# Attention weights through an SBUF ring, and the first layer norm on VectorE

## The chip, the cores and the metric

The kernel runs on one core of one Trainium2 chip. The metric is the device time of one execution in microseconds; lower is better. Three executions of the kernel before took 649.86, 651.52 and 653.16 us, median 651.52 us.

## What is computed

The input x is four sequences of 2048 tokens with 256 features. An attention layer with sign queries and keys and a sigmoid in place of a softmax is followed by a layer norm, a mixture of 32 experts with one expert per token, and a second layer norm.

```python
bq, bk, bv = sign(bv_q), sign(bv_k), sign(bv_v)
Q, K, V = sign(x * bq), sign(x * bk), x * bv
scores = einsum('btd,bsd->bts', Q, K) * d ** -0.5      # causal
attn = sigmoid(scores * 4.0)                           # zero above the diagonal
x = layernorm(x + einsum('bts,bsd->btd', attn, V))

top1 = argmax(softmax(x @ w_router)); gate = its probability
# each expert takes its first C = 320 tokens, in token order; y = w_down(silu(g) * u)
x = layernorm(x + where(accepted, y * gate, 0.0))
```

## The kernel before

The program is written engine by engine, and each engine runs its instructions in the order of the code. Semaphores are the only ties between engines. There are two phases: attention with routing, and the experts, which the change leaves as they are but for the name of one buffer.

**Attention.** A batch (one sequence) is cut into four groups of 512 query rows, g = 0 to 3, and group g attends to 4g + 4 blocks of 128 keys. So a batch has 40 steps, k = 0 to 39; group 0 owns steps 0 to 3, group 1 steps 4 to 11, group 2 steps 12 to 23 and group 3 steps 24 to 39. The last four steps of a group are on the diagonal and have 4, 3, 2 and 1 tiles of 128 queries, the others have 4. Batches 1 and 2 are the body of a loop, batches 0 and 3 are written out.

At each step TensorE first makes the scores of step k + 4 (`scores`, two matmuls of up to 512 columns into one of SB = 4 PSUM banks) and then multiplies the weights of step k with the values (`values`, three fp32r matmuls for each query tile: high times high, high times low, low times high). Between the two, ScalarE makes the sigmoid twice (`weights`): once rounded into the ring `hl_ring[:, 0]`, once in full in place in the PSUM bank. VectorE then subtracts (`low`): the PSUM bank minus the rounded half gives `hl_ring[:, 1]`. `scores` of step k + 4 waits until `low` of step k is done, since it overwrites the same bank; `values` of step k waits for it too.

**The rest of the attention phase** is hung onto these steps by tables that name, for each group, the step behind which a piece of work stands in its engine's order:

- SUM: VectorE adds attention output and x (`residual`, two adds of 128x512 for a group, L946). TensorE may not start the next group's `values` before, since they write the same banks.
- STATS: VectorE's row statistics (L953, L961). GpSimd then makes the reciprocal deviation (`rstd`), eight small instructions, among them two `pow`.
- NORM: ScalarE normalises a tile of 128x256 into `xrow` (`normalise`, L579), four tiles for a group.
- TURN, COPY, ROUTE: TensorE transposes the tiles (L767), ScalarE copies the result (L586), TensorE makes the router's logits (L775).
- PICK, COUNT, PLACE, EXPS, GATE: VectorE picks the expert (L971 to L983), TensorE counts tokens per expert (L785), VectorE works out the slot (`place`, L991 to L1006, seven instructions) and the gate (L1013 to L1021).
- SIGN, PREP, QUERY, KEY, VHIGH: signs, transposed queries, keys and rounded values of groups to come.

GpSimd has, besides `rstd`, three large elementwise instructions for each group, 128x1024 with two SBUF inputs: `values_signed` (L356), `values_low` (L363) and `rows_alone` (L394). For each group it also issues four indirect DMAs (`scatter`, L408), which put the rows into the expert buffer in DRAM. Its order in a batch starts with `rstd` of the last group of the batch before, ahead of which stands `values_low` of group 1.

**Experts.** For each of 32 experts TensorE transposes the rows, multiplies with gate, up and down weights in three fp32r parts; `a_buf` holds the activations there.

## Time and profile before

| | |
|---|---|
| median of three executions | 651.52 us |
| profiled execution | 649.86 us |
| its span | 648.0 us |
| TensorE busy | 593.9 us, 92% |
| VectorE busy | 422.0 us, 65% |
| ScalarE busy | 384.5 us, 59% |
| GpSimd busy | 395.9 us, 61% |
| share of TensorE in the chain that ended last | 78% |

The span is the time from the first to the last instruction in the trace; 1.9 us of the execution lie outside it. The attention phase fills some 14 to 350 us of the span, the hand-over to the experts (last group's routing, last scatter, first load) some 350 to 378 us, and the experts 378 us to the end. A matmul's end is modelled in this profile and matmuls overlap, so TensorE's busy share is not its share of peak; its idle time is what tells of waits.

### The profile page before, as it was taken

To read this page: it belongs to the slowest core of one execution; us is meant where nothing else is said; L and a number is where in the kernel's file an instruction comes from. 1 tells how busy PE (TensorE), PEld (TensorE's weight loads), DVE (VectorE), ACT (ScalarE), POOL (GpSimd) and SP (SyncE) were. 2 spreads that over 40 slices of the span, in tenths; PEclk is the share of its full clock that TensorE was granted. 3 is DMA by queue.
4 is the path that set the end of the run, shared out by engine and by line. 5 is a ranking of instruction groups with operands and counts; after the bars stand their busy time and mean duration, and the time that the engine had idled before them with its cause. 6 is when DMAs were issued, how large, how long until landed. Compare 5 with 4: busy or idle time off the path is not lost.

```text
span 648.0 us, 14613 instructions
## 1 busy us (share of the span) xinstructions
PE 593.9 (92%) x4214; PEld 503.8 (78%) x4214; DVE 422.0 (65%) x1012; ACT 384.5 (59%) x742; POOL 395.9 (61%) x579
## 2 busy tenths in 40 slices
PE   5999999799988999988997889999999999999960
PEld 4899988699877899887986557877888878778840
DVE  1557785978665777857776216677777666777740
ACT  4978777668768587785862324555545555554420
POOL 3564867477566578565764313666666666677772
PEclk9999999899989999999999699999999999999995
DMA  8982212221202222061110133655555565555300
GB/s 262 350 281 92 99 43 66 75 75 63 86 31 65 94 97 90 25 221 68 62 51 19 41 92 105 180 182 182 166 157 168 162 195 179 182 185 170 113 32 18
DMA packets 68205, 78.10 MB, mean 121 GB/s; under 512 B 7934, under 2 KB 59374, under 8 KB 68160
## 3 DMA queue, kind: packets, MB, share of 16 engines
q1 hardware_dynamic: 60992, 63.26, 31.9%
q0 software_dynamic: 7168, 14.30, 6.1%
q8 instruction: 21, 0.34, 0.2%
q14 instruction: 24, 0.20, 0.1%
HBM read 44.29 MB, written 37.90 MB: 127 GB/s over the span
## 4 chain that ended last, share of the span: by engine, by line
PE 78%; DVE 7%; issue 5%; POOL 3%; ACT 2%; DMA 2%; SPq 0%; DVEq 0%; POOLq 0%; ACTq 0%
PE ps L887 13%; PE ps L748 9%; PE ps L749 9%; PE ps L750 8%; PE ps L726 8%; PE ps L872 6%; PE ps L874 6%; PE ps L873 6%; PE ps L856 5%; PE ps L775 4%; PE ps L767 2%; POOL out_dram L489 2%; DVE hot L983 1%; PE ps L759 1%; DVE cand L978 1%
## 5 line engine op out<-in xcount | busy, mean ns | idle before, releaser
L748 PE MATMUL ps<-v_hl,hl_ring 128*128 128x256 f32 x544 | 178.0, 327 | 9.3 <-DVE xs L946 9.3
L749 PE MATMUL ps<-v_hl,hl_ring 128*128 128x256 f32 x544 | 154.5, 284 | 0.0
L750 PE MATMUL ps<-v_hl,hl_ring 128*128 128x256 f32 x544 | 154.2, 283 | 0.0
L489 POOL DMA_INDIRECT out_dram<-alone,ids x96 | 108.1, 1126 | 55.3 <-ACT alone L675 20.4
L748 PEld LDWEIGHTS ps<-v_hl,hl_ring 128*128 128x128 f32 x544 | 104.6, 192 | 25.0 <-DVE xs L946 10.7
L939 DVE TENSOR_TENSOR hl_ring<-ps,hl_ring 128x512 fp32r<-128x512 f32 (+3 forms) x160 | 93.0, 604 | 41.6 <-ACT ps L571 30.2
L569 ACT ACTIVATE hl_ring<-ps 128x512 fp32r<-128x512 f32 (+3 forms) x160 | 85.2, 532 | 55.7 <-PE ps L726 32.6
L408 POOL DMA_INDIRECT expert_rows<-xrow,slot x64 | 65.3, 1020 | 78.0 <-DVE xrow L1021 32.1
L749 PEld LDWEIGHTS ps<-v_hl,hl_ring 128*128 128x128 f32 x544 | 104.7, 192 | 2.5
L750 PEld LDWEIGHTS ps<-v_hl,hl_ring 128*128 128x128 f32 x544 | 104.2, 192 | 0.0
L887 PE MATMUL ps<-xall,a_buf 128*128 128x256 f32 (+1 forms) x384 | 95.9, 392 | 1.0 <-DVE a_buf L1100 1.0
L726 PE MATMUL ps<-q_t,k_t 128*128 128x512 bf16 (+3 forms) x320 | 87.7, 357 | 0.8 <-DVE hl_ring L939 0.8
L666 ACT ACTIVATE a_buf<-ps 128x320 f32<-128x320 f32 x64 | 28.0, 437 | 101.0 <-PE ps L874 101.0
L571 ACT ACTIVATE ps<-ps 128x512 f32<-128x512 f32 (+3 forms) x160 | 85.6, 535 | 0.0
L872 PE MATMUL ps<-hl_ring,v_hl 128*128 128x320 f32 x256 | 82.6, 323 | 0.1
L887 PEld LDWEIGHTS ps<-xall,a_buf 128*128 128x128 f32 (+1 forms) x384 | 61.0, 172 | 23.9 <-issue 10.6
L874 PE MATMUL ps<-hl_ring,v_hl 128*128 128x320 f32 x256 | 79.3, 310 | 0.0
L873 PE MATMUL ps<-hl_ring,v_hl 128*128 128x320 f32 x256 | 79.1, 309 | 0.0
L1100 DVE TENSOR_TENSOR a_buf<-a_buf,ps 128x320 f32<-128x320 f32 x64 | 31.2, 488 | 53.2 <-ACT a_buf L666 52.5
L872 PEld LDWEIGHTS ps<-hl_ring,v_hl 128*128 128x128 f32 x256 | 48.0, 188 | 12.6 <-issue 12.4
L675 ACT ACTIVATE alone<-z,zrs 128x256 f32<-128x256 f32 (+1 forms) x96 | 50.4, 590 | 9.1 <-POOL zrs L480 9.1
L873 PEld LDWEIGHTS ps<-hl_ring,v_hl 128*128 128x128 f32 x256 | 48.1, 188 | 0.0
(107 smaller groups left out, 1079.8 us busy)
## 6 DMA issues: line engine op xcount, KB each, us to landing
expert_rows<-xs SPq DMA_DIRECT2D x40, 258.0 KB, 7.4
xs<-expert_rows SPq DMA_DIRECT2D x32, 258.0 KB, 3.1
xall<-in_L_attn_x_dram SPq DMA_DIRECT2D x16, 512.0 KB, 4.7
out_dram<-alone SPq DMA_DIRECT2D x16, 512.0 KB, 3.2
xall<-in_L_ffn_w_gate_dram SPq DMA_DIRECT2D x32, 256.0 KB, 3.7
xall<-in_L_ffn_w_up_dram SPq DMA_DIRECT2D x32, 256.0 KB, 4.0
xall<-in_L_ffn_w_down_dram SPq DMA_DIRECT2D x32, 256.0 KB, 4.3
xs<-expert_rows SPq DMA_DIRECT2D x32, 64.5 KB, 3.0
```

Of the source, the lines that this page charges most:

```text
L489: g_.indirect_dma_start(out=out_rows, out_offset=bass.IndirectOffsetOnAxis(ap=ids[0:rows, n % U, t:t + 1], axis=0), in_=o_s[0:rows, p, t, ...
L569: s_.activation(hl_ring[:, 0, k % WRING, lo:GQ], ps[:, k % SB, lo:GQ], ACT.Sigmoid, scale=0.25)\
L571: s_.activation(ps[:, k % SB, lo:GQ], ps[:, k % SB, lo:GQ], ACT.Sigmoid, scale=0.25)\
L726: last = mm(o, k_t[:, c, j * P:(j + 1) * P], q_t[:, c, g * GQ + lo:(g + 1) * GQ], start=(c == 0), stop=(c == DC - 1 and not diag))
L748: mm(o, ah, v_hl[:, 0, j, :], start=(j == 0 and i % 2 == 0), stop=False, skip_group_check=True)
L749: mm(o, ah, v_hl[:, 1, j, :], start=False, stop=False, skip_group_check=True)
L750: last = mm(o, al, v_hl[:, 0, j, :], start=False, stop=(j == GT * g + i), skip_group_check=True)
L872: mm(o, wh, x_h[:, p, c, :], start=(c == 0), stop=False)
L873: mm(o, wh, x_l[:, p, c, :], start=False, stop=False)
L874: last = mm(o, wl, x_h[:, p, c, :], start=False, stop=(c == DC - 1))
L887: last = mm(o, act_h[:, p, f, t * P:t * P + m], raw[:, s, 4 + f, :], start=(f == 0), stop=(f == FC - 1))
L939: v_.tensor_tensor(hl_ring[:, 1, r, lo:GQ], ps[:, k % SB, lo:GQ], hl_ring[:, 0, r, lo:GQ].bitcast(F32), ALU.subtract).then_inc(al_ready, 1)
```

## The change

The change has four parts. (1) ScalarE writes the full sigmoid into a new SBUF ring `a_ring` with RING = 4 slots, ahead of the rounded one, where it wrote it in place in PSUM behind the rounded one; `low` subtracts from `a_ring`. (2) `scores` of step k + 4 waits for ScalarE's rounded half of step k, where it waited for VectorE's `low`. ScalarE now waits for `low` of step k - 4 before it writes the ring. (3) `normalise` moves from ScalarE to VectorE, as a `tensor_scalar` (subtract the mean, multiply), and `rstd` on GpSimd has six instructions where it had eight, two of them ahead of `normalise` where there were four; NORM names two halves of two tiles. (4) All tables of steps have new numbers.

```diff
-SUM = {0: (4, 4), 1: (10, 13), 2: (25, 25), 3: (41, 41)}
-STATS = {3: 3, 0: 7, 1: 16, 2: 26}
-NORM = {3: (6, 6, 7, 7), 0: (11, 11, 12, 13), 1: (21, 22, 23, 23), 2: (29, 31, 31, 31)}
-TURN = {3: 6, 0: 11, 1: 20, 2: 30}
...
+SUM = {0: (4, 5), 1: (12, 13), 2: (24, 25), 3: (40, 41)}
+STATS = {3: 3, 0: 7, 1: 15, 2: 27}
+NORM = {3: (5, 6), 0: (15, 15), 1: (23, 23), 2: (31, 31)}
+TURN = {3: 4, 0: 13, 1: 21, 2: 29}
...
-        a_buf = sb("a_buf", [P, 3 * FC * CAP], F32)
+        a_ring = sb("a_ring", [P, RING, GQ], F32)
...
-                g_.tensor_tensor(small[:, 6, :], mv[:, :, 0], mone[:, :], ALU.mult).then_inc(rstd_step, 1)
...
-                g_.tensor_tensor(small[:, 7, :], small[:, 6, :], small[:, 1, :], ALU.mult).then_inc(rstd_step, 1)
...
                 act.wait_ge(scores_ready, n + 1)
+                atleast(act, al_ready, n - RING + 1)
                 atleast(act, pv_done, n - WRING + 1)
+                s_.activation(a_ring[:, k % RING, lo:GQ], ps[:, k % SB, lo:GQ], ACT.Sigmoid, scale=0.25)\
+                    .then_inc(a_ready, 1)
                 s_.activation(hl_ring[:, 0, k % WRING, lo:GQ], ps[:, k % SB, lo:GQ], ACT.Sigmoid, scale=0.25)\
                     .then_inc(ah_ready, 1)
-                s_.activation(ps[:, k % SB, lo:GQ], ps[:, k % SB, lo:GQ], ACT.Sigmoid, scale=0.25)\
-                    .then_inc(a_ready, 1)
...
-                atleast(pe, al_ready, n - SB + 1)
+                atleast(pe, ah_ready, n - SB + 1)
...
-                v_.tensor_tensor(hl_ring[:, 1, r, lo:GQ], ps[:, k % SB, lo:GQ],
+                v_.tensor_tensor(hl_ring[:, 1, r, lo:GQ], a_ring[:, k % RING, lo:GQ],
                                  hl_ring[:, 0, r, lo:GQ].bitcast(F32), ALU.subtract).then_inc(al_ready, 1)
...
+            def normalise(G, turn, par, tiles=range(GT)):
+                dve.wait_ge(rstd_step, G * 6 + 2)
+                dve.wait_ge(mv_ready, (G + 1) * GT)
+
+                atleast(dve, scattered[par], turn * 16 * GT)
+                for i in tiles:
+                    v_.tensor_scalar(xrow[:, par, i, 0:D], res[par][:, i, :], mv[:, i, 0:1], small[:, 1, i:i + 1],
+                                     ALU.subtract, ALU.mult).then_inc(x1_ready, 1)
```

Other entries that matter below: ROUTE of group 3 goes from 8 to 6, its PICK from 9 to 10, its COUNT from 9 to 10 and its PLACE from 12 to 14; COUNT of group 0 goes from 18 to 19 and its PLACE stays at 23. After the last batch VectorE normalises behind `low_weights(0, 0)`.

Two places on VectorE, first of the kernel before, then of the changed one. The first is the end of group 0 (steps 4 to 6): `res<-ps,xall` is `residual`, `hl_ring<-...` is `low`, `q_t<-ps` the copy of the queries, `xrow<-xs` is `normalise` of the batch before's group 3. REGISTER_ALU and ISA are waits and counters.

```order
L946 ISA
L946 TENSOR_TENSOR res<-ps,xall 128x512
L946 ISA
L946 TENSOR_TENSOR res<-ps,xall 128x512
L953 BN_STATS stats<-res 128x6 x2
L936 REGISTER_ALU
L939 TENSOR_TENSOR hl_ring<-ps,hl_ring 128x512
L936 REGISTER_ALU
L939 TENSOR_TENSOR hl_ring<-ps,hl_ring 128x512
L927 REGISTER_ALU
L929 COPY q_t<-ps 128x2x512
```

```order
L934 TENSOR_TENSOR res<-ps,xall 128x512
L925 REGISTER_ALU
L928 TENSOR_TENSOR hl_ring<-a_ring,hl_ring 128x512
L934 ISA
L934 TENSOR_TENSOR res<-ps,xall 128x512
L941 BN_STATS stats<-res 128x6 x2
L952 REGISTER_ALU
L240 ISA
L957 TENSOR_SCALAR xrow<-xs,mv,small 128x256 x2
L925 REGISTER_ALU
L928 TENSOR_TENSOR hl_ring<-a_ring,hl_ring 128x512
L957 TENSOR_SCALAR xrow<-xs,mv,small 128x256 x2
```

Two normalisations now stand on each side of the `low` of step 6, behind the second `residual`, and VectorE waits for GpSimd's `rstd` (ISA of L240) ahead of them.

The second place is the end of `place` of group 3 in the steps behind the end of group 1: `seen`, `rt` and `slot` are `place`, `xs<-ps,xall` is the second `residual` of group 1, `xrow<-res` is `normalise` of group 0.

```order
L999 TENSOR_TENSOR seen<-seen,hots 128x32
L1000 REGISTER_ALU
L1001 TENSOR_SCALAR rt<-rt 128x4
L1003 SCALAR_TENSOR_TENSOR rt<-topd,rt 128x4
L1005 REGISTER_ALU
L1006 SCALAR_TENSOR_TENSOR slot<-rt 128x4
L936 REGISTER_ALU
L939 TENSOR_TENSOR hl_ring<-ps,hl_ring 128x512
L946 ISA
L946 TENSOR_TENSOR xs<-ps,xall 128x512
L953 BN_STATS stats<-xs 128x6 x2
```

```order
L996 TENSOR_TENSOR seen<-seen,hots 128x32
L997 REGISTER_ALU
L998 TENSOR_SCALAR rt<-rt 128x4
L1000 SCALAR_TENSOR_TENSOR rt<-topd,rt 128x4
L1002 REGISTER_ALU
L1003 SCALAR_TENSOR_TENSOR slot<-rt 128x4
L925 REGISTER_ALU
L928 TENSOR_TENSOR hl_ring<-a_ring,hl_ring 128x512
L952 REGISTER_ALU
L240 ISA
L957 TENSOR_SCALAR xrow<-res,mv,small 128x256 x4
```

Before, the second `residual` of group 1 came behind `place`; now it comes ahead of it, and four normalisations stand behind `place` and one `low`.

## Rows read from the trace of the kernel before

**Rows 1.** Windows: start:end, length, busy us of each engine (instructions), PEclk, DMA, GB/s.
```profile
14.00:345.00 331.00, 313.59 (x2661) 284.26 (x2660) 238.77 (x555) 245.80 (x502) 210.39 (x251) 0.99 0.31 102
94.00:345.00 251.00, 234.82 (x1998) 213.44 (x1998) 182.06 (x430) 182.23 (x373) 162.31 (x199) 0.99 0.24 77
...
378.00:611.00 233.00, 232.22 (x1280) 185.96 (x1280) 158.80 (x382) 118.75 (x206) 145.35 (x257) 1.00 0.55 166
```

**Rows 2.** Waits of TensorE, 14 to 345 us: total us, times, longest.
```profile
PE ps L748 <- DVE xs L946: 9.3, 4, 2.5
PE ps L785 <- DVE hot L983: 7.3, 7, 1.8
```

**Rows 3.** Waits of VectorE, 94 to 345 us.
```profile
DVE hl_ring L939 <- ACT ps L571: 22.9, 11, 3.4
DVE top L971 <- PE ps L775: 17.3, 10, 2.7
```

**Rows 4.** Timeline of VectorE and GpSimd, 116 to 121 us: start, us, instruction.
```profile
116.03 2.37 POOL L363 TENSOR_TENSOR v_hl<-z,v_hl 128x1024 fp32r<-128x1024 f32 x1 [2.71 <-ACT v_hl L554]
...
116.26 2.19 DVE L999 TENSOR_TENSOR seen<-seen,hots 128x32 bf16<-128x32 bf16 x1
118.36 1.92 POOL L394 TENSOR_TENSOR alone<-xrow,small 128x1024 f32<-128x1024 f32 x1
...
118.45 1.86 DVE L1003 SCALAR_TENSOR_TENSOR rt<-topd,rt 128x4 f32<-128x4 f32 x1
```

**Rows 5.** Single lines: duration ns min/median/max, first and last start.
```profile
L939 DVE TENSOR_TENSOR hl_ring<-ps,hl_ring x160: 281/680/693, 15.8 to 347.0; 128x512 fp32r<-128x512 f32 x112, 128x384 fp32r<-128x384 f32 x16, 128x256 fp32r<-128x256 f32 x16, 128x128 fp32r<-128x128 f32 x16
...
L999 DVE TENSOR_TENSOR seen<-seen,hots x16: 176/362/2196, 53.5 to 367.8; 128x32 bf16<-128x32 bf16 x16
...
L363 POOL TENSOR_TENSOR v_hl<-z,v_hl x15: 2371/2389/2478, 19.1 to 325.4; 128x1024 fp32r<-128x1024 f32 x15
...
L394 POOL TENSOR_TENSOR alone<-xrow,small x16: 1887/1897/1926, 37.2 to 358.5; 128x1024 f32<-128x1024 f32 x16
```

**Rows 6.** Groups by shape: busy us, mean ns, idle before them and its releasers.
```profile
L939 DVE TENSOR_TENSOR hl_ring<-ps,hl_ring 128x512 fp32r<-128x512 f32 x112 | 74.5, 683 | 28.2 <-ACT ps L571 18.0 <-ACT hl_ring L569 9.2 <-issue 0.6
L1027 DVE TENSOR_TENSOR v_hl<-xall,v_hl 128x1024 fp32r<-128x1024 f32 x32 | 38.8, 1215 | 0.0
...
L1105 DVE BATCH_NORM_STATS2 zst<-z 128x6 f32<-128x256 f32 x64 | 26.5, 414 | 0.0
...
L579 ACT ACTIVATE xrow<-res,small 128x256 f32<-128x256 f32 x24 | 13.3, 595 | 0.0
```

**Rows 7.** Timeline of TensorE's scores at two full steps of batch 2.
```profile
244.46 0.59 PE L726 MATMUL ps<-q_t,k_t 128*128 128x512 bf16 x2
246.32 0.61 PE L726 MATMUL ps<-q_t,k_t 128*128 128x512 bf16 x2
```

**Rows 8.** Timeline, batch 2: `low` of steps 5 and 6, and TensorE's scores ahead of `values` of step 5.
```profile
191.04 1.27 DVE L939 TENSOR_TENSOR hl_ring<-ps,hl_ring 128x512 fp32r<-128x512 f32 x2
...
191.90 0.50 PE L726 MATMUL ps<-q_t,k_t 128*128 128x384 bf16 x2
```

**Rows 9.** Timeline, start of batch 3: GpSimd, and scores ahead of `values` of step 4.
```profile
270.72 2.43 POOL L363 TENSOR_TENSOR v_hl<-z,v_hl 128x1024 fp32r<-128x1024 f32 x1
...
273.59 1.04 POOL L378 TENSOR_TENSOR small<-small,mhalf 128x4 f32<-128x4 f32 x1
...
274.13 0.59 PE L726 MATMUL ps<-q_t,k_t 128*128 128x512 bf16 x2
```

**Rows 10.** Timeline of VectorE, 226 to 260 us: `place` (first, sixth), `residual`, statistics.
```profile
227.80 0.28 DVE L991 TENSOR_TENSOR pm<-hot,ps 128x128 f32<-128x128 bf16 x1
...
228.68 0.16 DVE L1003 SCALAR_TENSOR_TENSOR rt<-topd,rt 128x4 f32<-128x4 f32 x1
...
234.78 0.69 DVE L946 TENSOR_TENSOR res<-ps,xall 128x512 f32<-128x512 f32 x1 [0.69 <-PE ps L750]
235.38 0.75 DVE L953 BATCH_NORM_STATS2 stats<-res 128x6 f32<-128x256 f32 x2
```

More of the change, by code:

```diff
@@ L33 @@
 GQ = GT * P
+RING = 4
 WRING = 5
@@ L364, in values_low @@
                     .then_inc(v_ready, 1)
+            RN = 6
             def rstd(G, par):
@@ L375, in rstd @@
                 g_.tensor_scalar(small[:, 0, :], var, EPS, None, ALU.add).then_inc(rstd_step, 1)
-                g_.tensor_tensor(small[:, 6, :], mv[:, :, 0], mone[:, :], ALU.mult).then_inc(rstd_step, 1)
+                atleast(pool, rstd_step, base + 1, settle=True)
+                g_.tensor_tensor(small[:, 1, :], small[:, 0, :], mhalf[:, :], ALU.pow).then_inc(rstd_step, 1)
                 atleast(pool, rstd_step, base + 2, settle=True)
-                g_.tensor_tensor(small[:, 1, :], small[:, 0, :], mhalf[:, :], ALU.pow).then_inc(rstd_step, 1)
+                g_.tensor_tensor(small[:, 2, :], var, small[:, 1, :], ALU.mult).then_inc(rstd_step, 1)
                 atleast(pool, rstd_step, base + 3, settle=True)
-                g_.tensor_tensor(small[:, 7, :], small[:, 6, :], small[:, 1, :], ALU.mult).then_inc(rstd_step, 1)
-                g_.tensor_tensor(small[:, 2, :], var, small[:, 1, :], ALU.mult).then_inc(rstd_step, 1)
+                g_.tensor_tensor(small[:, 3, :], small[:, 2, :], small[:, 1, :], ALU.mult).then_inc(rstd_step, 1)
+                atleast(pool, rstd_step, base + 4, settle=True)
+                g_.tensor_scalar(small[:, 4, :], small[:, 3, :], EPS / 4, None, ALU.add).then_inc(rstd_step, 1)
                 atleast(pool, rstd_step, base + 5, settle=True)
-                g_.tensor_tensor(small[:, 3, :], small[:, 2, :], small[:, 1, :], ALU.mult).then_inc(rstd_step, 1)
-                atleast(pool, rstd_step, base + 6, settle=True)
-                g_.tensor_scalar(small[:, 4, :], small[:, 3, :], EPS / 4, None, ALU.add).then_inc(rstd_step, 1)
-                atleast(pool, rstd_step, base + 7, settle=True)
                 g_.tensor_tensor(small[:, 5, :], small[:, 4, :], mhalf[:, :], ALU.pow).then_inc(rstd_step, 1)
@@ L567, in weights @@
                 act.wait_ge(scores_ready, n + 1)
+                atleast(act, al_ready, n - RING + 1)
                 atleast(act, pv_done, n - WRING + 1)
+                s_.activation(a_ring[:, k % RING, lo:GQ], ps[:, k % SB, lo:GQ], ACT.Sigmoid, scale=0.25)\
+                    .then_inc(a_ready, 1)
                 s_.activation(hl_ring[:, 0, k % WRING, lo:GQ], ps[:, k % SB, lo:GQ], ACT.Sigmoid, scale=0.25)\
                     .then_inc(ah_ready, 1)
-                s_.activation(ps[:, k % SB, lo:GQ], ps[:, k % SB, lo:GQ], ACT.Sigmoid, scale=0.25)\
-                    .then_inc(a_ready, 1)
-            def normalise(G, turn, par, tiles=range(GT)):
-                act.wait_ge(rstd_step, G * RN + 4)
-                atleast(act, scattered[par], turn * 16 * GT)
-                for i in tiles:
-                    s_.activation(xrow[:, par, i, 0:D], res[par][:, i, :], ACT.Identity,
-                                  bias=small[:, 7, i:i + 1], scale=small[:, 1, i:i + 1]).then_inc(x1_ready, 1)
             def copy_x1t(G):
@@ L610, in batch @@
                         bb = b - 1 if g == 3 else b
-                        turn = 2 * b + {3: -1, 0: 0, 1: 0, 2: 1}[g]
-                        for i in range(GT):
-                            if k == NORM[g][i]:
-                                normalise(bb * NG + g, turn, g % 2, range(i, i + 1))
                         if k == COPY[g]:
@@ L646, in _ @@
             batch(B - 1, False, True)
-            normalise(B * NG - 1, 2 * B - 1, 1)
             copy_x1t(B * NG - 1)
@@ L837, in _ @@
             G = B * NG - 1
-            pe.wait_ge(al_ready, B * NS)
+            pe.wait_ge(ah_ready, B * NS)
             keep_warm(14)
@@ L1047, in batch @@
                         G = (b - 1 if g == 3 else b) * NG + g
+                        turn = 2 * b + {3: -1, 0: 0, 1: 0, 2: 1}[g]
                         if k == STATS[g]:
                             statistics(G, g % 2)
+                        for half in range(2):
+                            if k == NORM[g][half]:
+                                normalise(G, turn, g % 2, range(half * GT // 2, (half + 1) * GT // 2))
                         if k in (PICK[g], PICK[g] + 1):
@@ L1075, in _ @@
             low_weights(0, 0)
+            normalise(G, 2 * B - 1, 1)
             low_weights(0, 1)
```

35 lines of the change are left out of this document (17 added, 18 removed).

## The prediction

> **What bounds the kernel now.** I first read the busy times by stage, then what each engine waits for, then single instructions. In the experts' stage TensorE is busy 232.2 of 233 us [rows 1]; no instruction of that stage changes, so I take its time as it is. In the attention stage TensorE is busy 313.6 of 331 us [rows 1], and its idle time has two causes, both on VectorE: 9.3 us for `residual` and 7.3 us for the picked expert [rows 2]. So the most that any reordering can win here is about 17 us, and whatever makes VectorE late at a place where TensorE needs it is lost. VectorE is busy 238.8 us there, ScalarE 245.8 [rows 1]: neither is full, but VectorE works in bursts. The reader should see three stocks of slack. One is VectorE's waiting for ScalarE's sigmoid, 22.9 us in batches 1 to 3 [rows 3]: there it is ahead, and this time is free. The second, 17.3 us for the logits [rows 3], is free only if work can move into it, and the order is fixed. The third is the lead of each `low` over its `values`. A full step takes TensorE 1.86 us [rows 7], of which 0.43 are scores (1024 columns at the full clock of 2.4 GHz, granted at 0.99 [rows 1]) and 1.43 values, and four steps of scores are ahead; but behind the end of a group the lead is thin. `Low` of step 5 ends at 191.04 + 0.64 = 191.68, and `values` of step 5 can start at 191.90 + 0.43 = 192.33 [rows 8]: 0.65 us.
>
> **The lock between GpSimd and VectorE.** The timeline shows what this change turns on. `Seen` (L999, two inputs in SBUF) starts at 116.26 and ends at 118.45, just when GpSimd's `values_low` ends (116.03 + 2.37); L1003, also with two SBUF inputs, then ends with GpSimd's next one, `rows_alone` [rows 4]. Undisturbed L999 takes 176 ns, at worst 2196 [rows 5]. The 160 `low`, whose one input is in PSUM, never take over 693 ns [rows 5], though many overlap these GpSimd instructions. So a VectorE instruction with two SBUF inputs waits for a large GpSimd instruction to end, and one that reads PSUM does not. The change moves all 160 `low` from the second kind to the first.
>
> **Part 1, `low` from SBUF.** Its own duration: 683 ns for 512 columns from PSUM, 1215 for 1024 from SBUF (L1027) [rows 6]. The difference is 1.04 ns a column, and that leaves 150 ns fixed in both: no gain. The bounds of this term are 0 and, if the fixed part were a third smaller, -50 ns each, -8 us of VectorE time; I take 0. The Trainium skill ("VectorE: DVE Perf Modes", The TRN2 errata) gives a fixed 58 cycles for SBUF and 120 for PSUM sources, which would make each `low` 65 ns shorter, an estimate of 10 us of VectorE time in all; by it the sum below would be some 2 us smaller, and the rows here do not bear it out.
>
> The locks: in the trace 46 large GpSimd instructions lie between 14 and 361 us, some 2.4 or 1.9 us each [rows 5], 102 us in all. Today 20 of them already hold up a two-input instruction, 37 us together (L999's 2.19 us is the pattern [rows 4]). I laid the starts of the 160 `low` against the 46: 22 have a `low` starting in them, and from that start to GpSimd's end it is 32.4 us in sum; 5 us of it is time in which another instruction is held up already. New: 27 us, of it 18 in batches 1 to 3. Bounds: 0 if `low` isn't held, and 46 times 1.4 (a start anywhere in such an instruction, with a `low` every 2 us) = 64, less the 37 held already and half replaced, so 45. I take 27.
>
> **Part 2, scores wait for ScalarE.** `Scores` of step k + 4 and `values` of step k waited for the same `low`. Now the scores can run first while `low` is late: up to 0.43 us back at each late `low`. TensorE's two costly waits are for other work [rows 2], not for a `low`, so this is worth 0 to 3 us, and only where part 1 makes `low` late; I take 1. ScalarE waits for `low` of step k - 4 in both kernels (through the scores before, for the ring now): nothing.
>
> **Part 3, `normalise` on VectorE.** It takes 64 times 595 ns [rows 6] off ScalarE, which TensorE does not wait for: worth 0. On VectorE a 128x256 instruction from SBUF at one column a cycle takes 414 ns [rows 6]; at two columns a cycle it would be 150 + 133 = 283. So 64 x 0.28 to 0.41 = 18 to 26 us; I take 22, of it 17 in batches 1 to 3. The Trainium skill ("SBUF — State Buffer", Who interferes with whom) says that `tensor_scalar` can take a two-port mode and then shares a lock with everything on GpSimd, descriptor writing for its DMAs included. By it the shorter duration holds, and a normalisation may also wait for a `scatter`. No row here shows it.
>
> `Rstd` loses two small instructions; about 0.4 us sooner. VectorE now waits for it itself, with the `low` of the next step behind. At the start of batch 3 `pow` ends at 273.59 + 1.04 = 274.63 [rows 9], while VectorE cannot come there before `values` of step 3 have ended at about 274.1 and `residual` and statistics are done, 275.5. So this wait is covered by 0.9 us.
>
> **Part 4, where TensorE meets `normalise`.** This is the path. Each item is a race from one event, undisturbed; residual with statistics is 1.34 us (234.78 to 236.12), `place` 1.04 + 0.2 + 0.1 = 1.35 [rows 10], `low` 0.63, two normalisations 0.7.
> Turn of group 3 (step 4): `values` of step 3 end at 274.1. VectorE does residual, statistics, two normalisations, `low`, two normalisations: 1.34 + 0.7 + 0.63 + 0.7 = 3.4, so 277.5. TensorE is through with `values` of step 4 at 274.13 + 0.43 + 1.43 = 276.0 [rows 9] and has 0.9 us of transposes: it waits 0.8 us. With `values_low` on GpSimd at 270.72 to 273.15 [rows 9] in the way of `low` of step 4 it is 1.7. I take 1.2, three times: 3.6.
> Turn of group 0 (step 13): from the end of `values` of step 11, VectorE has residual, statistics, `low`, `place`, `low`, four normalisations: 1.34 + 0.63 + 1.35 + 0.63 + 1.4 = 5.35. TensorE has two full steps, 3.7. It waits 1.6, four times: 6.4.
> Turn of group 1 (step 21): `place` of group 0 needs the counts behind step 19. When they end, VectorE still has some 2.3 us of `low` and gate, less the 0.35 us of the counts themselves, then `place` and four normalisations, 2.75; TensorE has 3.4. It waits 1.3, four times: 5.2. Turn of group 2 finds VectorE in time.
> End of batch: pick and counts of group 2 stand one step later than before, and TensorE needs `residual` of group 3 at the first step of the next batch: 0.5, three times: 1.5.
> Together 16.7 us.
>
> What goes: the second `residual` of group 1 no longer stands behind `place`, and logits of group 3 come two steps earlier against a pick one step later. Of the 16.6 us [rows 2] three waits of 2.4 and three of 1.75 lie at these two places, 12.5 us. With `low` itself held up, some of it comes back: -11.
>
> **Blocks that run out of slack.** In batches 1 to 3 VectorE gets 18 + 17 = 35 us more, against 22.9 us of waits for ScalarE [rows 3] that can give way. The excess, 12 us, is partly the very races of part 4, and partly fits into the logits' waits: 6 us of it I count as new, 0 to 12 as bounds.
>
> **The last group.** VectorE normalises four tiles in 1.4 us behind an `rstd` 0.4 us sooner, where ScalarE needed four times 0.53: -1.3 us, as that stretch is one chain.
>
> **Sum**, against the profiled 649.86 us (span 648.0 and 1.9 outside): 16.7 - 11 + 6 - 1 - 1.3 = +9.4, so 659.3; that execution is 1.7 us under the median, of which I give half to the forecast: 660 us.
>
> **Rivals.** (a) The removed waits win: if VectorE's slack takes blocks and normalisations and TensorE waits at no turn, only -12.5 - 1.3 is left, and 2 us of races: 638 to 648, faster. For it: the two waits in rows 2 are real and the new order does avoid them; batch 0 has slack of 4 us and more at most steps. Against: it needs races lost by 1.3 to 1.6 us on paper to be won; it decides if a turn finds four tiles ready, that is if VectorE is two steps ahead at steps 13 and 21. 10%. (b) It comes out even: the blocks cost 2 us and turns 9, as GpSimd's large instructions fall beside VectorE's waits: 649 to 655. 17%. (c) VectorE becomes the bound: with 45 us of blocks and 26 of normalisations it would be busy 239 + 71 = 310 of 331 us, with no room for the logits' and residuals' waits (about 30 us): some 20 to 35 us longer, 670 to 686. 20%. The forecast's own case, 655 to 670: 53%. (d) That `low` isn't held by GpSimd at all (then 651 to 656) lies within b and the forecast, since the rows show the lock in some 20 places.
>
> **How the numbers follow.** About 0.5% is what a measurement of this kernel can tell from no change, so faster is under 648.3 and slower is over 654.8. Chances: faster 0.10 (rival a), same 0.17 (b), slower 0.73 (forecast and c). The range 650 to 677 leaves out a, a sliver of b and the upper half of c.
>
> **What would show it.** In the new profile: `low` with maxima of 2.5 to 3 us and a total well above 93 us; VectorE's busy time in the attention stage 275 to 295 us; ScalarE's down by 34; TensorE's waits at the transposes (for `xrow`) some 10 to 17 us where there were none, those for `residual` of group 1 and for the picked expert mostly gone; idle time of TensorE in that stage 25 to 30 us; the experts' stage unchanged within 0.5 us. `Low` never over 0.7 us would refute the lock, no waits for `xrow` would refute part 4, and an experts' stage of another length would point to something I haven't seen.

## The result and the profile after

The changed kernel takes 673.74 us (median of four, 671.27 to 676.01) against 651.40 us (649.86 to 653.16) for the kernel before: a ratio of 1.0341, 95% interval 1.0295 to 1.0387. It is slower, as forecast, but by 22 us where the forecast had 9. The profiled execution took 673.75 us, its span 671.9.

The windows of the changed kernel, attention and experts (columns as in [rows 1]):

```profile
14.00:369.00 355.00, 328.17 (x2657) 291.81 (x2655) 284.25 (x616) 215.46 (x441) 223.84 (x221) 0.96 0.28 95
...
402.00:635.00 233.00, 233.00 (x1277) 186.17 (x1277) 158.61 (x382) 119.14 (x207) 145.37 (x256) 0.99 0.54 163
```

The last `values` matmul ends at 373.0 us of the span, where it was 349.8: 23.2 us later. The hand-over to the experts' first transpose takes 27.9 us, where it was 28.9, and the experts 271.0, where it was 269.3. So nearly all of the loss is in attention. TensorE's waits there, of the changed kernel (14 to 372 us; what answers to [rows 2]):

```profile
PE ps L756 <- DVE xrow L957: 13.6, 11, 3.1
PE ps L756 <- DVE q_t L918: 7.2, 3, 2.6
PE ps L737 <- DVE xs L934: 2.9, 4, 1.8
PE ps L737 <- DVE res L934: 2.2, 6, 0.7
PE ps L737 <- DVE hl_ring L928: 0.8, 2, 0.5
PE ps L774 <- DVE hot L980: 0.2, 1, 0.2
```

That is 26.9 us of idle time against 17.4 before: +9.5, hardly off the forecast. The waits for `residual` and `hot` fell from 16.6 to 5.3 us, and waits at the transposes took their place. Idle time explains less than half of the 23.2 us. Most of the rest is in the PEclk column: 0.96 over 355 us, where [rows 1] have 0.99 over 331. At 0.5 TensorE runs at 1.2 GHz in place of 2.4. Cut into windows of 4 us and summed as 4 times (1 - granted clock), the attention stage loses 15.4 us to the clock, before 3.4: +12.0. Together that is 21.5 of the 23.2 us; where the last 1.7 us are stays open. I call the sum over the windows the clock loss below. It lies directly behind the new waits (windows of the changed kernel):

```profile
108.00:112.00 4.00, 1.73 (x12) 1.32 (x11) 4.00 (x11) 0.45 (x1) 2.40 (x6) 0.97 0.00 0
112.00:116.00 4.00, 3.69 (x19) 3.30 (x20) 3.80 (x9) 1.61 (x4) 2.89 (x4) 0.60 0.32 114
...
264.00:268.00 4.00, 2.02 (x9) 1.38 (x10) 4.00 (x6) 0.10 (x1) 3.09 (x2) 0.67 0.00 0
268.00:272.00 4.00, 4.00 (x17) 3.37 (x16) 2.98 (x4) 4.00 (x7) 2.82 (x4) 0.50 0.40 130
```

First TensorE (the first busy number) works 1.7 or 2.0 us of four, then it works on at half speed. The place of the second pair, as a timeline of the changed kernel (turn of group 2):

```profile
260.61 0.61 PE L715 MATMUL ps<-q_t,k_t 128*128 128x512 bf16 x2
...
261.49 2.38 POOL L364 TENSOR_TENSOR v_hl<-z,v_hl 128x1024 fp32r<-128x1024 f32 x1
261.52 5.50 DVE L957 TENSOR_SCALAR xrow<-res,mv,small 128x256 f32<-128x256 f32 x4
...
264.07 0.77 PE L756 MATMUL ps<-ident,xrow 128*128 128x128 f32 x4 [1.43 <-DVE xrow L957]
264.12 2.42 POOL L357 TENSOR_TENSOR z<-xall,bv_row 128x1024 f32<-128x1024 f32 x1 [0.25 <-POOL v_hl L364]
266.75 1.12 PE L756 MATMUL ps<-ident,xrow 128*128 128x128 f32 x4 [1.91 <-DVE xrow L957]
...
267.66 1.06 PE L715 MATMUL ps<-q_t,k_t 128*128 128x512 bf16 x2
```

Four normalisations that take 1.6 us alone take 5.50, beside two of GpSimd's large instructions back to back. TensorE waits 1.43 and 1.91 us, and then two scores of the same shape take 1.06 us that took 0.61 ahead of the waits.

The locks themselves, of the changed kernel (single lines as in [rows 5], then groups by shape as in [rows 6]):

```profile
L928 DVE TENSOR_TENSOR hl_ring<-a_ring,hl_ring x160: 278/683/3229, 14.7 to 368.1; 128x512 fp32r<-128x512 f32 x112, 128x384 fp32r<-128x384 f32 x16, 128x256 fp32r<-128x256 f32 x16, 128x128 fp32r<-128x128 f32 x16
...
L957 DVE TENSOR_SCALAR xrow<-xs,mv,small x32: 391/406/2520, 56.6 to 379.9; 128x256 f32<-128x256 f32 x32
```

```profile
L928 DVE TENSOR_TENSOR hl_ring<-a_ring,hl_ring 128x512 fp32r<-128x512 f32 x112 | 110.6, 999 | 20.9 <-ACT hl_ring L573 16.9 <-PE ps L739 1.6 <-ACT a_ring L571 1.0
...
L957 DVE TENSOR_SCALAR xrow<-res,mv,small 128x256 f32<-128x256 f32 x32 | 19.2, 662 | 0.3
...
L957 DVE TENSOR_SCALAR xrow<-xs,mv,small 128x256 f32<-128x256 f32 x32 | 15.5, 537 | 2.5 <-POOL small L380 2.4
```

`Low` has nearly the median that it had from PSUM, 683 ns (before 680), but for 512 columns a mean of 999 and a maximum of 3229. All 30 `low` of more than 750 ns overlap a large GpSimd instruction, and 28 of them end 0.54 to 0.56 us behind its end. In the kernel before 28 `low` start inside such instructions, and none takes longer. All its shapes together take 133.5 us where they took 93.0. `Normalise` takes 34.7 us where 64 times 0.406 is 26; 6 of the 64 were held.

The experts' stage is 1.7 us longer. It begins at half clock in the changed kernel and at full clock in the kernel before (windows just behind its first transposes, changed kernel, then kernel before):

```profile
401.00:405.00 4.00, 4.00 (x13) 1.59 (x14) 0.82 (x1) 0.70 (x1) 0.53 (x4) 0.61 0.61 188
```

```profile
379.00:383.00 4.00, 3.94 (x22) 2.40 (x21) 0.82 (x1) 0.70 (x1) 0.33 (x3) 1.00 0.73 227
```

Summed as above, the half clock costs 1.7 us there. Directly ahead TensorE waits 2.89 us for the first load, before 2.11. The other traces agree: of all 18, the six with a granted clock of 1.00 over the first 40 us of the stage have a stage of 269.3 to 269.7 us, the twelve with 0.96 one of 270.6 to 271.1.

### The profile page after: what moved, and what is told of

Its sections match the earlier page's. It is cut to its first block, busy times and chain, and to the rows that moved or that the text cites. A ratio compares the mean times of both kernels' runs of the same rounds, so it can differ in the third digit from the quotient of the medians.

```text
span 671.9 us, 14554 instructions
## 1 busy us (share of the span) xinstructions
PE 608.5 (91%) x4214; PEld 511.0 (76%) x4214; DVE 468.0 (70%) x1076; ACT 352.4 (52%) x678; POOL 409.1 (61%) x547
## 4 chain that ended last, share of the span: by engine, by line
PE 70%; DVE 8%; issue 7%; POOL 6%; ACT 5%; DMA 1%; SPq 0%; DVEq 0%; POOLq 0%; ACTq 0%
PE ps L876 13%; PE ps L737 7%; PE ps L738 6%; PE ps L715 6%; PE ps L739 6%; PE ps L861 6%; PE ps L863 5%; PE ps L862 5%; PE ps L845 5%; PE ps L764 4%; PE ps L756 3%; DVE xrow L957 2%; ACT hl_ring L573 2%; POOL out_dram L490 2%; DVE hl_ring L928 2%
## 5 line engine op out<-in xcount | busy, mean ns | idle before, releaser
L928 DVE TENSOR_TENSOR hl_ring<-a_ring,hl_ring 128x512 fp32r<-128x512 f32 (+3 forms) x160 | 133.5, 848 | 31.5 <-ACT hl_ring L573 27.0
L571 ACT ACTIVATE a_ring<-ps 128x512 f32<-128x512 f32 (+3 forms) x160 | 86.4, 540 | 83.0 <-PE ps L718 51.7
L737 PEld LDWEIGHTS ps<-v_hl,hl_ring 128*128 128x128 f32 x544 | 106.0, 195 | 24.1 <-DVE xs L934 3.8
L738 PEld LDWEIGHTS ps<-v_hl,hl_ring 128*128 128x128 f32 x544 | 106.2, 195 | 2.8
L739 PEld LDWEIGHTS ps<-v_hl,hl_ring 128*128 128x128 f32 x544 | 105.4, 194 | 0.0
L876 PE MATMUL ps<-xall,a_ring 128*128 128x256 f32 (+1 forms) x384 | 95.9, 392 | 1.0 <-DVE a_ring L1102 1.0
L655 ACT ACTIVATE a_ring<-ps 128x320 f32<-128x320 f32 x64 | 28.0, 438 | 102.7 <-PE ps L863 102.7
L876 PEld LDWEIGHTS ps<-xall,a_ring 128*128 128x128 f32 (+1 forms) x384 | 60.9, 171 | 24.0 <-issue 10.6
L1102 DVE TENSOR_TENSOR a_ring<-a_ring,ps 128x320 f32<-128x320 f32 x64 | 31.2, 488 | 55.6 <-ACT a_ring L655 55.6
L395 POOL TENSOR_TENSOR alone<-xrow,small 128x1024 f32<-128x1024 f32 x16 | 33.4, 2086 | 40.2 <-DVE xrow L957 29.7
L861 PEld LDWEIGHTS ps<-hl_ring,v_hl 128*128 128x128 f32 x256 | 48.1, 188 | 12.4 <-issue 12.2
```

Source lines behind the costliest of these rows:

```text
L571: s_.activation(a_ring[:, k % RING, lo:GQ], ps[:, k % SB, lo:GQ], ACT.Sigmoid, scale=0.25)\
L737: mm(o, ah, v_hl[:, 0, j, :], start=(j == 0 and i % 2 == 0), stop=False, skip_group_check=True)
L738: mm(o, ah, v_hl[:, 1, j, :], start=False, stop=False, skip_group_check=True)
L739: last = mm(o, al, v_hl[:, 0, j, :], start=False, stop=(j == GT * g + i), skip_group_check=True)
L861: mm(o, wh, x_h[:, p, c, :], start=(c == 0), stop=False)
L876: last = mm(o, act_h[:, p, f, t * P:t * P + m], raw[:, s, 4 + f, :], start=(f == 0), stop=(f == FC - 1))
```

## The experiments

My theory: (1) GpSimd's large instructions hold `low` and `normalise`, (2) TensorE therefore waits at the turns, and (3) the granted clock falls behind such waits and costs as much again. Rivals: the new order alone is bad, whatever GpSimd does; or the clock's fall has another cause or costs nothing.

| run | median us | ratio to the kernel before, 95% interval | idle | clock loss |
|---|---|---|---|---|
| kernel before | 651.40 | 1 | 17.4 | 3.4 |
| changed kernel | 673.74 | 1.0341 [1.0295, 1.0387] | 26.9 | 15.4 |
| e1_before_low_sbuf | 658.74 | 1.0122 [1.0068, 1.0175] | 22.6 | 8.6 |
| e2_before_norm_dve | 662.80 | 1.0206 [1.0160, 1.0251] | 24.5 | 10.2 |
| e4_before_tables | 656.05 | 1.0095 [1.0066, 1.0123] | 18.3 | 10.2 |
| e3_after_low_psum | 656.92 | 1.0102 [1.0058, 1.0147] | 19.3 | 5.2 |
| e12_after_norm_act | 671.12 | 1.0363 [1.0297, 1.0429] | 27.9 | 18.7 |
| e5_after_short_pool | 644.30 | 0.9922 [0.9897, 0.9947] | 13.2 | 0.0 |
| e6_before_short_pool | 635.95 | 0.9781 [0.9720, 0.9843] | 7.0 | 1.7 |
| e13_after_split_pool | 672.84 | 1.0347 [1.0316, 1.0379] | 27.1 | 13.7 |
| e14_before_split_pool | 641.08 | 0.9860 [0.9831, 0.9889] | 9.8 | 3.4 |
| e7_after_turns_later | 665.65 | 1.0253 [1.0193, 1.0314] | 25.6 | 5.1 |
| e8_after_filler | 669.58 | 1.0314 [1.0252, 1.0376] | 19.2 | 0.0 |
| e9_after_norm_imm | 666.30 | 1.0242 [1.0215, 1.0269] | 25.5 | 13.7 |
| e16_after_low_psum_turns | 652.44 | 1.0042 [1.0017, 1.0066] | 16.4 | 3.4 |
| e10_before_place_later | 642.33 | 0.9876 [0.9843, 0.9908] | 11.7 | 3.4 |
| e15_before_split_place | 641.83 | 0.9898 [0.9852, 0.9944] | 11.6 | 1.7 |
| e17_before_place_count | 641.14 | 0.9867 [0.9834, 0.9899] | 11.5 | 0.0 |

The kernel before had 651.40 us beside the changed kernel and medians of 649.26 to 650.27 us beside the other runs, so small differences are read from the ratios. Idle and clock loss are of TensorE in the attention stage of one profiled execution each, in us.

### One part alone, or undone

`Low` from SBUF alone, in the kernel before (scores still wait for `low`; part (2) of the change was not tried by itself):

```diff
-                v_.tensor_tensor(hl_ring[:, 1, r, lo:GQ], ps[:, k % SB, lo:GQ],
+                v_.tensor_tensor(hl_ring[:, 1, r, lo:GQ], a_ring[:, k % RING, lo:GQ],
```

> The kernel before with one part of the change alone: low subtracts from a ring in SBUF, all tables and everything else as before. Theory (a VectorE instruction with SBUF inputs is held by GpSimd's large instructions): low's longest instruction goes from 0.69 us to over 2.3 us, all 160 together from 93 us to 115 to 130 us, and the time to 654 to 663 us. Rival (the order of the steps, not the place of the weights, costs the time): low stays at 93 us, or grows with no effect, 650 to 653 us.

`Normalise` on VectorE alone, in the kernel before, at that kernel's steps:

```diff
-                    s_.activation(xrow[:, par, i, 0:D], res[par][:, i, :], ACT.Identity,
-                                  bias=small[:, 7, i:i + 1], scale=small[:, 1, i:i + 1]).then_inc(x1_ready, 1)
+                    v_.tensor_scalar(xrow[:, par, i, 0:D], res[par][:, i, :], mv[:, i, 0:1], small[:, 1, i:i + 1],
+                                     ALU.subtract, ALU.mult).then_inc(x1_ready, 1)
```

> The kernel before with normalise on VectorE at the same steps, and nothing else. Theory: 64 instructions of 0.41 us, a good part of them held by GpSimd's large instructions, and TensorE waits at some transposes: 655 to 665 us. Rival (order): 64 x 0.41 = 26 us fit into VectorE's waits, 650 to 654 us.

The tables alone: all of the change's tables, nothing else.

> The kernel before with the changed tables alone, normalise on ScalarE in the two halves that the table names. Theory: TensorE still waits 2.2 us at the turn of group 3, three times, for the copy of the queries, and its clock falls there, but the waits at residual and counts are gone: 650 to 660 us. Rival (order): 668 us or more.

All three times came out within their ranges: +8.7, +12.8 and +6.0 us. In `e1_before_low_sbuf` all 160 `low` together take 133.9 us, above the 115 to 130 expected and as much as in the changed kernel:

```profile
L941 DVE TENSOR_TENSOR hl_ring<-a_ring,hl_ring 128x512 fp32r<-128x512 f32 (+3 forms) x160 | 133.9, 862 | 23.9 <-ACT a_ring L573 12.0 <-ACT hl_ring L571 7.9 <-issue 3.6
```

So the same held time costs more or less by where the steps put it.

In `e2_before_norm_dve` the held instruction is `normalise`, 763 ns on average for the even groups; for the odd ones, of which only the last touches a large GpSimd instruction, the bare 407.

```profile
L954 DVE TENSOR_SCALAR xrow<-res,mv,small 128x256 f32<-128x256 f32 x32 | 23.4, 763 | 0.0
...
L954 DVE TENSOR_SCALAR xrow<-xs,mv,small 128x256 f32<-128x256 f32 x32 | 11.9, 407 | 2.5 <-POOL small L378 2.4
```

The third was near for another reason than expected. The wait for the copy of the queries is 0.3 us, not three times 2.2; the waits of `e4_before_tables` are for `low` and for the keys:

```profile
PE ps L726 <- DVE hl_ring L939: 9.2, 5, 4.2
PE ps L726 <- ACT k_t L560: 7.6, 4, 4.2
```

Neither wait costs the changed kernel more than 0.8 us. Here `normalise` and its wait for `rstd` stand on ScalarE at steps chosen for VectorE (ScalarE waits 18.2 us for `rstd`), so the 6 us are not the price of the tables in the changed kernel.

Next the reverse, one part undone in the changed kernel. `Low` back in PSUM:

```diff
-                atleast(pe, ah_ready, n - SB + 1)
+                atleast(pe, al_ready, n - SB + 1)
...
-                v_.tensor_tensor(hl_ring[:, 1, r, lo:GQ], a_ring[:, k % RING, lo:GQ],
+                v_.tensor_tensor(hl_ring[:, 1, r, lo:GQ], ps[:, k % SB, lo:GQ],
```

> The changed kernel with low undone: the full sigmoid in place in PSUM, scores wait for low. Tables and normalise as changed. Theory (locks on low and on normalise share the loss, with the clock behind them): low back at 93 us, but normalise still held and the turn of group 3 still ahead of the queries: 660 to 669 us. Rival (order alone): 671 to 676 us, as the changed kernel. Rival (low alone): 650 to 655 us.

The time fell by more than expected: from 1.034 to 1.010, 16 us. So `low` from SBUF costs 9 us alone and 16 on top of the others, here together with part (2), which this edit undoes too. `Normalise` back on ScalarE (the second diff above the other way round, `rstd` with eight instructions):

> The changed kernel with normalise (and the longer rstd) back on ScalarE; low stays in SBUF and the tables stay. If the parts add up as they do when made alone in the kernel before (low +8.7, tables +6.0), this is 650 + 15 = 664 to 666 us, so normalise on VectorE is worth 8 to 10 us of the 22, and the granted clock loses some 8 to 10 us here where it loses 15 in the changed kernel. Rival (the parts hurt each other, since the held low and the held normalise share the same bursts of VectorE): without normalise the low alone does little harm, 656 to 661 us. Rival (the tables were written for normalise on VectorE and ScalarE now comes late at the turns): 668 us or more.

The last rival held: undoing this part gives nothing back. ScalarE's waits in `e12_after_norm_act` point to why:

```profile
ACT v_hl L556 <- POOL z L358: 24.7, 5, 7.7
...
ACT xrow L582 <- POOL small L382: 13.8, 7, 4.4
```

Its `normalise` stands where the tables put it for VectorE, and the sigmoids of the next steps stand behind its wait for `rstd`. A part whose tables were written with it can't be priced by undoing it alone.

### GpSimd's large instructions

```diff
+                m = D if isinstance(b, int) and b == 0 else 64
-                g_.tensor_tensor(v_hl[:, 1, sl, :], v_f32, v_hl[:, 0, sl, :].bitcast(F32), ALU.subtract)\
+                g_.tensor_tensor(v_hl[:, 1, sl, 0:m], v_f32[:, :, 0:m], v_hl[:, 0, sl, 0:m].bitcast(F32), ALU.subtract)\
```

and the same in `values_signed` and `rows_alone`, in both kernels; three quarters of the columns are left out in batches 1 to 3.

> The changed kernel with GpSimd's three large instructions of each group (L356, L363, L394) cut from 256 to 64 columns a tile in batches 1 to 3. It leaves out three quarters of the columns of the values' low half, of the signed values and of the rows for unrouted tokens there, so its time is that of less GpSimd work with every VectorE instruction as it was. Theory (lock): the long low and normalise instructions go in batches 1 to 3 (mean of the 128x512 low from 999 towards 700 to 750 ns), the waits for xrow at the turn of group 2 shrink from 9.7 us to under 5, the granted clock falls less, and the time is 655 to 662 us. Rival (VectorE simply has too much work and the wrong order, the lock is a side effect): low gets short, but the waits for xrow and q_t stay at 15 us or more, and the time is 668 to 673 us.

> The same cut of GpSimd's three large instructions (64 of 256 columns in batches 1 to 3, so the same part left out) in the kernel before. Theory (lock): there low isn't held up by them, only the small instructions of place and the like are, 37 us of VectorE time in all but mostly beside slack; TensorE's waits for residual, 9.3 us, fall by a half or more, since the second residual stands behind a held place: 642 to 647 us, against 650 of the kernel before. Rival (the gain of the cut has nothing to do with low and normalise, it would be as large here as in the changed kernel): 634 to 640 us.

Both fell by more than expected, and the kernel before by what its rival said: GpSimd costs it 2.2% (14 us) too. But the changed kernel falls by 4.2 points (27 us), and of the 3.4 points between the two 1.4 are left (9 us). `Low` in `e5_after_short_pool`, where it had 999:

```profile
L931 DVE TENSOR_TENSOR hl_ring<-a_ring,hl_ring 128x512 fp32r<-128x512 f32 x112 | 86.4, 783 | 26.1 <-ACT hl_ring L576 22.8 <-PE ps L742 1.9 <-issue 0.8
```

So some 13 us of the 22 hang on these three instructions, the clock loss behind the holds included. Shorter instructions also bring GpSimd's results sooner, and no run separates the two; but in the changed kernel VectorE waits 0.2 us for GpSimd's results, ScalarE 5.5 us, and TensorE for neither of these two engines, so I put the 13 us down to the lock. Then the same work in four pieces each, nothing left out:

```diff
-                g_.tensor_tensor(v_hl[:, 1, sl, :], v_f32, v_hl[:, 0, sl, :].bitcast(F32), ALU.subtract)\
-                    .then_inc(v_ready, 1)
+                for i in range(GT):
+                    o = g_.tensor_tensor(v_hl[:, 1, GT * q + i, :], v_f32[:, i, :],
+                                         v_hl[:, 0, GT * q + i, :].bitcast(F32), ALU.subtract)
+                o.then_inc(v_ready, 1)
```

> The changed kernel with each of GpSimd's three large instructions of a group (128x1024) written as four of 128x256, nothing left out. If the lock is handed over at the end of a GpSimd instruction, as the trace reads, a low or a normalise that meets one waits for 0.6 us at most, not 2.4: maximum of low about 1.3 us in place of 3.2, its mean for 512 columns 800 to 880 ns in place of 999, and the time 655 to 664 us, of the 14 us that the short instructions (64 of 256 columns) won here more than in the kernel before about a half. Rival (back to back, GpSimd's pieces hold the lock like one long instruction): maxima stay at 2.5 us and more, time within 3 us of 673.

> The same split of GpSimd's large instructions into four pieces each in the kernel before, nothing left out. If the lock is handed over between pieces, the instructions of place (seen, rt, slot) are held for 0.6 us each at most (maximum of seen about 0.8 us in place of 2.2), TensorE's waits for residual behind place fall, and the time is 643 to 648 us, a gain of 2 to 6 us on the kernel before; GpSimd's own time grows by some 0.15 us a piece, 16 us of the attention stage, beside slack. Rival (the pieces hold like one instruction, and only the fixed parts are added): 649 to 653 us.

The second gained more than expected, 9 us: the lock is mostly handed over between the pieces. `Seen` in `e14_before_split_pool` has a maximum of 610 ns, where [rows 5] have 2196. But `hot` (of pick) has 3041:

```profile
L1004 DVE TENSOR_TENSOR seen<-seen,hots x16: 176/287/610, 52.0 to 356.7; 128x32 bf16<-128x32 bf16 x16
...
L988 DVE TENSOR_TENSOR hot<-iota_d,topd x16: 291/292/3041, 48.2 to 354.1; 128x128 bf16<-128x128 f32 x16
```

It was held twice from the first of the four pieces of `values_low` to the end of the last (3.04 and 3.02 us). Why these holds pass over the ends of pieces is open.

The first is a miss, though most locks became shorter (mean `low` for 512 columns 827 ns, `normalise` at most 943, waits for `xrow` 13.6 to 6.1 us). The maximum of `low` is 2916 ns where 1.3 us were expected: two `low`, of 2.9 and 2.2 us, were held through a row of `values_low` pieces; all others take 1.24 us or less. TensorE's waits in `e13_after_split_pool` and a timeline of it show where the gain went:

```profile
PE ps L742 <- DVE xs L939: 6.2, 4, 1.8
PE ps L761 <- DVE xrow L962: 6.1, 14, 1.0
PE ps L720 <- ACT hl_ring L578: 4.8, 2, 2.7
```

```profile
186.71 2.79 POOL L358 TENSOR_TENSOR z<-xall,bv_row 128x256 f32<-128x256 f32 x4 [0.28 <-POOL v_hl L367]
...
189.52 1.06 ACT L560 ACTIVATE v_hl<-z 128x1024 fp32r<-128x1024 f32 x1 [8.65 <-POOL z L358]
...
190.97 0.40 PE L720 MATMUL ps<-q_t,k_t 128*128 128x128 bf16 x2 [2.72 <-ACT hl_ring L578]
```

GpSimd is now late (its three lines take 143 us, 108 before the split). ScalarE waits 8.65 us for the signed values with the sigmoids queued behind, and TensorE waits for those. The waits for `residual` grew from 5.1 to 7.1 us, and those for the copy of the queries stayed at 7.2.

Immediate numbers in `normalise`:

```diff
-                    v_.tensor_scalar(xrow[:, par, i, 0:D], res[par][:, i, :], mv[:, i, 0:1], small[:, 1, i:i + 1],
+                    v_.tensor_scalar(xrow[:, par, i, 0:D], res[par][:, i, :], 0.01, 0.9,
```

> The changed kernel with two immediate numbers in normalise in place of the mean and the reciprocal deviation of each row, so layer norm's two scalars are left out there; same instruction, same tiles. Tells what a normalisation costs by its operands. If the two scalars per row keep it at one column a cycle, it falls from 391 ns at the least to some 280 (150 + 133), and 64 of them save 7 us of VectorE, of which TensorE's waits at the turns see 2 to 4 (four tiles in a row, 0.1 each, ten turns): 668 to 672 us. If two columns a cycle also bring a new kind of lock with GpSimd, its maximum stays at 2.4 us or more. Rival (a 32-bit instruction from SBUF runs at one column a cycle whatever its operands): 391 ns and 672 to 675 us.

```profile
L957 DVE TENSOR_SCALAR xrow<-res x32: 279/288/2500, 39.5 to 347.9; 128x256 f32<-128x256 f32 x32
```

So the two scalars per row cost 0.12 us of 0.41, and both forms are held as long. The 7 us gained are more than the 2 to 6 expected. They happen to be what 64 times 0.12 us make, but the profiled executions, 6.8 us apart, show 1.4 us less idle time, 1.7 us less clock loss and 1.3 us less in the experts' stage, which starts at full clock here; the remaining 2.4 us are open.

### The clock

The turn of group 3 two steps later, behind the copy of the queries:

```diff
-TURN = {3: 4, 0: 13, 1: 21, 2: 29}
+TURN = {3: 6, 0: 13, 1: 21, 2: 29}
...
-ROUTE = {3: 6, 0: 15, 1: 23, 2: 31}
+ROUTE = {3: 8, 0: 15, 1: 23, 2: 31}
```

> The changed kernel with TURN of group 3 at step 6 in place of 4 and ROUTE at step 8 in place of 6: the transposes that waited 7.2 us for the copy of the queries (q_t, three times) stand behind two more full steps. Theory with the clock: the wait goes (q_t under 1 us) and with it the fall of the granted clock directly behind (windows 112 to 116, 204 to 212 and 296 to 304 us, about 5 to 6 us of the 15 lost); part of the wait may come back at the pick, one step behind: 660 to 666 us. Rival (only the wait itself counts, the clock would have fallen anyway, elsewhere): 666 to 670 us. Rival (the wait moves on to another place on VectorE): 671 to 675 us.

Idle time falls by 1.3 us only, since the waits for `residual` (2.9 us), the picked expert (2.3) and `low` (0.7) take most of it back, but the clock loss falls by 10.3 and the time by 8.1. The attention stage of `e7_after_turns_later`, with 288.04 us of VectorE work in seven us less:

```profile
14.00:362.00 348.00, 322.32 (x2682) 287.87 (x2680) 288.04 (x624) 214.81 (x440) 224.79 (x221) 0.99 0.29 96
```

Then work is added where TensorE would wait:

```diff
+                            if g in (2, 3):
+                                keep_warm(10, bank=M0)
                             pe.wait_ge(qt_ready, prepared)
```

> The changed kernel with ten matmuls of 512 columns (2.1 us at full clock, results not used) ahead of the transposes of groups 2 and 3, seven times in all, 15 us of TensorE work more; they fill waits of 1.4 to 3.1 us. Theory (the granted clock falls because TensorE stood still there, and costs time of its own): the granted clock stays at 0.9 or more behind these places, so 6 to 10 us of the 15 lost come back, while fillers that are longer than the wait they fill cost up to 3 us: 664 to 670 us, faster than the changed kernel although work is added. Rival (the clock falls for another reason, or its fall costs nothing): 674 to 682 us.

4 us faster by the medians with 15 us of work more. By the ratios it is 2 us, and the intervals overlap, so that it is faster at all is not certain. Waits fall by 7.7 us, so without a price of the clock it would be 7 us slower, a ratio of 1.045; the interval ends at 1.038. The granted clock is 1.00 throughout the attention stage of `e8_after_filler`:

```profile
14.00:366.00 352.00, 332.62 (x2752) 290.74 (x2751) 290.70 (x624) 214.79 (x440) 223.43 (x221) 1.00 0.28 95
```

Both remedies together, `low` in PSUM and the turn later:

> The changed kernel with low back in PSUM (alone: 657 us) and the turn of group 3 two steps later (alone: 666 us). What is left of the change is normalise on VectorE and its tables. Theory (the two edits take away different waits, q_t 3.6 us and its clock are still there with low in PSUM): 650 to 654 us, so of the 22 us at most 4 are left for normalise. Rival (with low in PSUM the wait for the copy of the queries is short already and the other waits at the turns stay, xrow 13 us): 655 to 659 us.

The time is what the theory said: of 22 us 3 are left for `normalise` and the tables. As its rival said, TensorE still waits for `xrow`, in `e16_after_low_psum_turns`:

```profile
PE ps L755 <- DVE xrow L956: 14.8, 9, 3.2
```

but 16.4 us in all, no more than the kernel before, with the same clock loss.

### Versions that beat both

`Place` of group 3 behind the second `residual` of group 1, in the kernel before:

```diff
-TURN = {3: 6, 0: 11, 1: 20, 2: 30}
+TURN = {3: 6, 0: 12, 1: 20, 2: 30}
...
-PLACE = {3: 12, 0: 23, 1: 31, 2: 38}
+PLACE = {3: 13, 0: 23, 1: 31, 2: 38}
```

> The kernel before with place of group 3 one step later (13 in place of 12), behind the second residual of group 1, and the turn of group 0 at step 12 in place of 11. It takes the wait that the change removed (three times 2.4 us for residual, L946) and nothing else of the change. Theory: 5 to 8 us faster than the kernel before, 642 to 646 us, if the turn of group 0 still finds its tiles and pick doesn't come late. Rival (the work behind residual is only passed on, and TensorE waits at the turn or at counts instead): 648 to 652 us.

8 us faster: the wait that the change removed was real and could be had for two numbers. TensorE's waits in `e10_before_place_later`:

```profile
PE ps L785 <- DVE hot L983: 7.6, 7, 1.8
...
PE ps L748 <- DVE xs L946: 1.8, 1, 1.8
```

With GpSimd's instructions split as well:

> The kernel before with both edits that won alone: place of group 3 behind the second residual of group 1 with the turn of group 0 one step later (-8 us), and GpSimd's large instructions in four pieces each (-9 us). Both take away the same three waits of 2.4 us for residual, the one by the order, the other by a shorter hold on place. Theory (mostly the same wait): 638 to 642 us, 0 to 3 us under the better of the two. Rival (they add up, since each also shortens other waits): 632 to 636 us.

The theory held: it is mostly one wait with two remedies, and they don't add. With the counts of group 3 one step later (COUNT of group 3 from 9 to 10):

> The kernel before with place of group 3 at step 13 and the turn of group 0 at step 12 (alone 642.3 us), and the counts of group 3 at step 10 in place of 9. In the trace of that kernel TensorE waits three times 1.7 us for the picked expert at exactly that place, and once falls to the half clock directly behind. Theory (waits priced with the clock behind them): the three waits and some clock go, 5 to 7 us less, 635 to 638 us. Rival (the same VectorE work is late at the next place, the residual of group 1 or the low of step 14): 640 to 643 us.

The rival held: `hot` falls to 3.8 us and `low` takes it over, in `e17_before_place_count`:

```profile
PE ps L726 <- DVE hl_ring L939: 5.6, 5, 1.5
PE ps L785 <- DVE hot L983: 3.8, 7, 1.0
```

The four versions at 641 to 642 us can't be told apart; the simplest is the edit of two numbers.

## Why the prediction was right or wrong

**The step that failed** is the form of the sum in part 4: each wait of TensorE was priced at its own length, and no term stood for the granted clock behind it. That term is 12.0 us, more than the waits' 9.5, and `e8_after_filler` and `e7_after_turns_later` show it apart. The step that took the experts' time as it is fell to the same missing term, 1.7 us. The hint was in the trace of before: 0.99 in [rows 1] with waits of up to 2.5 us in [rows 2] is a clock loss of 3.4 us, and I used the number only to turn columns into time.

**"Turn of group 2 finds VectorE in time"** failed too: 9.7 of the 13.6 us for `xrow` are there (3.1 to 3.3 us in each of the first three batches). The sum had raced undisturbed durations; four normalisations meet `values_low` and `values_signed` back to back. The turns of groups 0 and 1 were forecast at 6.4 and 5.2 us and took 2.3 and 1.6. The total of the idle time was near by cancellation, which is luck.

**Turn of group 3**: forecast 3.6 us for `normalise`, measured 7.2 for the copy of the queries. That copy stands behind the last two normalisations on VectorE, and the transposes use its bank; the race was priced without it.

**Removed waits**: forecast -11 with 1.5 back at the end of the batch; 16.6 fell to 5.3. Right, and `e10_before_place_later` confirms that the wait behind `place` was worth having.

**Part 1**: right in kind. Its own duration is unchanged, a median of 683 ns where it was 680, as taken; so no run shows the shorter fixed part that the Trainium skill ("VectorE: DVE Perf Modes", The TRN2 errata) gives for SBUF. Held time was forecast at 27 us (0 to 45) and is 40. Laying starts of the old order against GpSimd's instructions misses that a held `low` moves the next ones into the following instruction.

**Part 3**: 18 to 26 us forecast, 34.7 measured: 26 at one column a cycle, the upper bound, and 9 held, which I had put in a sentence beside the sum. ScalarE's time in attention fell from 245.8 to 215.5, by 30 of the forecast 34.

**Blocks out of slack** (+6): no wait of its own; it is the turn of group 2. **Last group** (-1.3): the hand-over is 1.0 us shorter. **Experts**: forecast within 0.5 us, measured +1.7, the half clock at the start of the stage.

The time lies in the range that I gave to rival (c), VectorE as the bound, but not by its mechanism: VectorE is busy 284 of 355 us where it had 310 busy, and TensorE's idle time grew by 9.5 us, not by 20 to 35.

## What to carry to other kernels

Price a wait of TensorE by its length and by the granted clock behind it; where a trace has waits near each other of 1.5 us and more, look at the clock in the windows directly behind. Moving a frequent VectorE instruction from one PSUM and one SBUF input to two SBUF inputs left its own duration as it was, and cost 9 to 16 us here beside large GpSimd instructions; splitting these mostly shortens the holds, and helps only while GpSimd has slack. A part whose steps were chosen with it can be priced neither by adding it alone nor by undoing it alone. Look for a late wait that two numbers of a table can move, before moving data or work between engines.
